# Group-norm reciprocal root: ScalarE square root, VectorE reciprocal and one Newton step in place of the integer trick and three Newton steps

**Trace summary.** How to read it: one execution, slowest core, us unless ns; L and a number is a source line. 1 busy time by engine, 2 the same in 40 slices (tenths; PEclk the granted TensorE clock), 3 DMA queues, 4 the chain that set the end, 5 groups by cost and what they waited for, 6 DMA issues and landing times.

```text
span 228.5 us, 3674 instructions; the slowest of 8 cores (224.1 to 228.5 us)
## 1 busy us (share of the span) xinstructions
PE 214.1 (94%) x1359; PEld 138.2 (60%) x1359; DVE 177.9 (78%) x285; ACT 106.9 (47%) x198; POOL 134.3 (59%) x81
## 2 busy tenths in 40 slices
PE   8989999999999899999999989999788799999992
PEld 8974665756445353546534645634334599999992
DVE  1472688999998999999995889979746776978542
ACT  2043322645534484536875684565405345556101
POOL 8970828069999569996699996090000043728700
PEclk9999999999999999999999999999998868888887
DMA  6830788521442000000000000000000000001012
GB/s 131 265 113 23 157 211 227 158 57 24 103 106 48 4 1 0 3 0 3 4 0 1 3 0 3 0 3 0 0 0 0 0 4 0 3 0 49 22 39 79
DMA packets 8162, 10.54 MB, mean 46 GB/s; under 512 B 2832, under 2 KB 4880, under 8 KB 8144
## 3 DMA queue, kind: packets, MB, share of 16 engines
q1 hardware_dynamic: 6496, 7.35, 12.2%
q0 software_dynamic: 1072, 2.89, 5.2%
q10 hardware_dynamic: 576, 0.07, 0.2%
HBM read 2.89 MB, written 1.05 MB: 17 GB/s over the span
## 4 chain that ended last, share of the span: by engine, by line
PE 72%; DVE 17%; DMA 4%; issue 3%; ACT 2%; SPq 0%; DVEq 0%; ACTq 0%
PE pv L498 12%; PE st L468 12%; PE work L519 10%; PE pv L480 10%; DVE mpart L776 8%; PE work L613 6%; DVE acc L926 4%; PE work L621 3%; DMA y<-in_x 3%; PE work L571 3%; PE work L550 3%; PE work L584 2%; PE st L458 2%; PE pv L444 2%; PE work L525 1%
## 5 line engine op out<-in xcount | busy, mean ns | idle before, releaser
L654 ACT ACTIVATE probs<-st 128x512 f32<-128x512 f32 x144 | 77.9, 608 | 50.7 <-PE st L468 38.2
L776 DVE TENSOR_REDUCE mpart<-work 128x1 f32<-128x512 f32 x128 | 78.9, 676 | 4.5 <-PE work L519 4.4
L750 POOL TENSOR_TENSOR acc<-acc,probs 128x1024 f32<-128x1024 f32 x28 | 68.9, 2481 | 1.7
L468 PE MATMUL st<-qs,ks 128*128 128x512 f32 x128 | 48.7, 434 | 0.4 <-DMA qs<-mrow 0.3
L519 PE MATMUL work<-ks,qs 128*128 128x512 f32 x128 | 46.7, 427 | 1.1 <-DVE mpart L776 0.6
L468 PEld LDWEIGHTS st<-qs,ks 128*128 128x128 f32 x128 | 23.1, 188 | 23.5 <-ACT probs L654 15.9
L760 POOL TENSOR_TENSOR acc<-probs 128x1024 f32<-128x1024 f32 x4 | 10.5, 2626 | 42.0 <-ACT ks L656 42.0
L519 PEld LDWEIGHTS work<-ks,qs 128*128 128x128 f32 x128 | 23.2, 188 | 18.7 <-DVE mpart L776 14.1
L750 POOL TENSOR_TENSOR acc<-probs 128x1024 f32<-128x1024 f32 x8 | 19.9, 2503 | 24.6 <-ACT probs L654 24.6
L480 PE MATMUL pv<-probs,vt 128*32 128x512 f32 x256 | 33.0, 602 | 0.0
L926 DVE TENSOR_TENSOR acc<-acc,probs 128x1024 f32<-128x1024 f32 x20 | 32.5, 1648 | 0.6
(11 more groups left out here) (88 smaller groups left out, 240.8 us busy)
## 6 DMA issues: line engine op xcount, KB each, us to landing
y<-in_x SPq DMA_DIRECT2D x4, 256.0 KB, 5.7
qs<-part_hi SPq DMA_DIRECT2D x16, 64.0 KB, 2.0
qs<-part_lo SPq DMA_DIRECT2D x16, 64.0 KB, 2.0
ks<-attn POOLq DMA_DIRECT2D x8, 128.0 KB, 3.7
qs<-attn SPq DMA_DIRECT2D x16, 64.0 KB, 2.0
out<-attn SPq DMA_DIRECT2D x4, 256.0 KB, 2.2
ks<-part_lo POOLq DMA_DIRECT2D x7, 128.0 KB, 4.1
wqkv<-in_qkv_wT SPq DMA_DIRECT2D x1, 768.0 KB, 9.3
```

What stands on the lines that cost most here:

```text
L468: mm(bank, ks[g][:, j, blk * P:(blk + 1) * P], qs[g][:, c, j, :], start=True, stop=True).then_inc(s_st, 1)
L654: last = nc.scalar.activation(probs[:, n % PRING, part], bank, ACT.Exp)
L750: pool.tensor_tensor(a, first, probs[:, n % PRING, :], ALU.add).then_inc(s_addp, 1)
L776: last = dve.reduce_max(mpart[:, TB * j + tb, half:half + 1], bank, AX.X)
```

**Timings so far.**

| what | value |
|---|---|
| time, median of 3 runs | 228.18 us (227.72 to 235.49) |
| the profiled execution's own time | 230.27 us |
| its span, slowest core (core 4) | 228.5 us |
| spans of the eight cores | 224.1 to 228.5 us |
| mean granted TensorE clock, core 0 and core 4 | 0.992 and 0.947 |
| busy share of the span: TensorE, VectorE, GpSimd, ScalarE | 94%, 78%, 59%, 47% |
| chain that ended last, by engine: TensorE, VectorE, DMA | 72%, 17%, 4% |
| scaling of the biases on ScalarE, L706, 128x4 | 0.20 us |

**Task.**

```python
# layer 0 (8 heads of 32 channels, 32 groups)
mu, var = g.mean(-1), g.var(-1)                  # g: 8 channels x 1024 positions
h = (g - mu) * rsqrt(var + 1e-5) * gn_w + gn_b
qkv = qkv_w @ h + qkv_b
w = softmax((q * scale).T @ (k * scale));  a = w @ v
x = x + proj_w @ a + proj_b
# layer 1 (1 head, q and k of 32 channels, v of 256)
q, k, v = Wq @ x, Wk @ x, Wv @ x
out = gamma * (v @ softmax(q.T @ k).T) + x
```

**Modification.** VectorE no longer guesses the reciprocal root by integer arithmetic on the bits of the variance. ScalarE reads G2's bank, takes the square root of the variance into a new tile `std`, and raises a new semaphore; VectorE waits for it and takes the reciprocal. One Newton step follows where there were three. The square root is an activation function that the kernel did not use before; the others are Identity, Copy and Exp.

```diff
-NEWTON = 3
+NEWTON = 1
...
+        std = sb("std", [P, KT])
...
+        s_std = sem("s_std")
...
             def use_entry(e):
                 what = e[0]
                 if what == "H":
+                    wait_filled(act, ("G2",))
+                    nc.scalar.activation(std[:, :], work[:, place[("G2",)] % WORK_BANKS, 0:KT], ACT.Sqrt).then_inc(s_std, 1)
                     wait_used(act, ("G2",))
...
             def affine(bank):
 
                 var = bank[:, 0:KT]
+                dve.wait_ge(s_std, 1)
+                dve.reciprocal(rstd[:, :], std[:, :]).then_inc(s_rsqrt, 1)
                 dve.tensor_scalar(half_var[:, :], var, -0.5, None, ALU.mult).then_inc(s_rsqrt, 1)
-                dve.tensor_scalar(rstd[:, :].bitcast(I32), var.bitcast(I32), -0.5, float(0x5F3759DF), ALU.mult,
-                                  ALU.add).then_inc(s_rsqrt, 1)
                 for i in range(NEWTON):
```

More of the change, by code:

```diff
@@ L25 @@
 F32R = mybir.dt.float32r
-I32 = mybir.dt.int32
 ACT = mybir.ActivationFunctionType
```

**Estimate beforehand.** The prediction took TensorE's filler products, ending at 17.13 us, to bound the start, not VectorE's Newton steps. Normalisation changes had no effect on the end; the exponentials' table reload added 0.6: 228.2 + 0.6 = 228.8 us, range 227.5 to 230.2.

**After the run.** New time over old: 1.0134, so slower.

| | before | after |
|---|---|---|
| time, median | 228.12 us (227.72 to 235.49, 6 executions) | 231.87 us (230.14 to 236.74, 6 executions) |
| ratio after to before | | 1.0134, 95% interval 1.0072 to 1.0196 |
| span of the slowest core in the profile | 228.5 us | 230.0 us |
| busy time of TensorE, VectorE, ScalarE on that core | 214.1, 177.9, 106.9 us | 214.8, 179.3, 109.7 us |

The kernel became slower by 1.3%, some 3 us. The ratio leaves out executions in a second, slower state, in which the cores of one die or of both show a lower granted clock; the medians are over all six.

The account below looks back on a forecast made before the run.

Parts of the forecast that it names:

- The reload forecast at 0.6 us: Ahead of the first exponential, behind the copy ending at 42.38 us: exponentials' table load of 1.28 us, 0.6 us on the path.
- The slack of 0.8 us for the normalisation: Before the first product of queries and keys: h's first half ends about 16.3 us, TensorE's fillers at 17.13 us.
- a table load behind the weights' scaling: On ScalarE from 13.1 to 14.4 us: the square root's load; 1.64 us later, 1.16 saved, h begins 0.5 us later.
- Two Newton steps less, 1.16 us: VectorE's normalisation: two steps of 0.58 us each removed, with no effect on the end because the fillers set the start.
- strongest way to slower: Both loads fully on the path (2.6 us), late h 0.5 us, gap costs clock: 235.3 us; slower by over 2% 0.03.
- a price of the gap: In the slower case, the gap costs granted clock as between cores 0 and 4 (0.992 and 0.947), 4.0 us of span.

**Why the prediction missed.**

**The main cause of the outcome.** The square root evicts the exponentials' table from ScalarE, and the table comes back in front of the first exponential, where ScalarE has no time to spare. The load runs from 42.43 to 43.71 us between a copy that ends at 42.41 and an exponential that begins at 43.72. TensorE waits 1.1 us for that exponential, VectorE 1.21 us for TensorE, and the next block of value products comes 1.2 us late. On cores at equal clock the kernel after took 1.3 to 1.5 us longer than before, about half of the measured 3 us; the other half goes with the granted clock, below. With that load moved alone to 28.6 us, where ScalarE sat idle, cores took the time of before at equal clock (224.3 us at 0.991, before 224.3, after 225.7); with an unread square root put alone into the kernel before, they took the time of after (225.7).

**The reload forecast at 0.6 us, since VectorE would have maxima in hand.** This is the term of the sum that was mis-sized: it measured 1.2 to 1.5 us. The place was right, ahead of the first exponential behind the third copy of values, and so was the mechanism, TensorE's scores waiting for their banks. VectorE did have work in hand, 1.86 us of it, which lasted to 44.42 us and so just over TensorE's stop, which ended at 44.37. But TensorE then ran two scores by key first (0.99 us), and the next maximum could begin only at 45.63, so VectorE stood still for 1.21 us. It is the pacing engine of that stretch: in the kernel before it ran sixteen maxima without a gap, for 9.64 us. So nearly the whole load landed on the path: 1.2 us in the trace, 1.3 to 1.5 us on cores at equal clock. With that, the sum would have been 229.5 to 229.7 us, still inside the forecast range; what took the time out of it is the granted clock, below.

**The slack of 0.8 us for the normalisation, of which a table load behind the weights' scaling, less two Newton steps, would use 0.5 us.** The sizes were right where the weights landed as assumed: on a core of the kernel after where their scaling ended at 12.94 us (forecast 13.11), h began at 15.82 (forecast 16.0), and the first product came at 16.97 us without a wait. On the slowest core after it held by luck, as the scaling ended at 11.93 us there; the fillers still set the first product, at 17.15 us. It did not hold on every core, since the step was sized on one: the scaling ended at 13.11 us on the profiled core before, but between 11.50 and 14.06 us over the eight. After, four cores whose weights landed late kept TensorE waiting 0.33 to 0.68 us for h. With only the exponentials' table moved, two cores waited 1.03 and 1.13 us, and their spans were 1.2 and 1.3 us longer than those of two cores at the same clock that did not wait (223.9 against 222.7 and 225.3 against 224.0). With both tables loaded early no core waited. So the second cost is real on such cores, and whether the slowest core is one of them is chance; in none of the profiled executions was it. With only the exponentials' table moved, the median spans at equal clock were within 0.2 us of before.

**Two Newton steps less, 1.16 us, that don't reach the end.** Right: with both new loads hidden, h began at 14.85 us on the slowest core, the first product still at 17.0 us or later, and the spans at equal clock were 222.9 us as before (0.998 to 1.000) and at the other clocks within 0.3 us of it.

**The range, 227.5 to 230.2 us.** It gave the granted clock no room; the forecast counted the clock only as a price of the gap, in its strongest way to slower. The gap cost none in its stretch: the clock stayed at 1.00 from 43 to 52 us on all eight cores. The two cores of before that this price was read from, 0 and 4, were both granted 0.99 up to 180 us and parted only behind it (0.96 and 0.79 from 200 to 229 us). The clock of that last stage moves the time by more than the change does. Before, single cores took 222.9 us at a mean clock of 1.00 and 228.7 us at 0.947, and the slowest of eight is timed. In the first comparison most executions before took near 228.0 us. Their clocks were not taken, but it is the time that goes with a slowest core at 0.983 (a later execution of 227.95 us had 226.0 us of span at that clock); most after took over 231 us, with the slowest core at 0.945 to 0.951. Of the measured 3 us, then, 1.3 to 1.5 us are the reload, with the late h of some cores in it. The rest goes with the clock that the executions were granted. Whether the change has a part in that stays open: the kernel after had every core at 0.98 or more in 3 of 20 executions and before in 18 of 57, but with both tables loaded early, at the time of before for equal clock, it was 5 of 26. In one comparison before had it in 7 of 10 executions and the kernel after in none of 7.

The Trainium skill's page "ScalarE: Activation LUTs", section "What ACT_TABLE_LOAD costs", gives 1283 ns for the load and with a drain about 2.66 us for a switch. The load agrees (1.28 us); a second part does not show here, as the load began 0.02 us behind the copy and the exponential 0.01 us behind the load, and the measurement decides.

**What to carry to other kernels.**

A function that is new to ScalarE had two prices here: its own table load, and the reload of the table that it evicted, which landed where that table was next used. Look there for idle time on ScalarE, and if there is none put a tiny activation of the returning function into an earlier gap: here one moved load gave back the 1.3 to 1.5 us. An engine's work in hand covers a stop only until it runs out, so count it against the moment at which its feeder next delivers, not against the stop alone: here 1.86 us of maxima outlasted TensorE's stop, and VectorE still stood for 1.21 us. And read the slack of a start-up step on all cores, not on the one that the profile shows.

**What the runs showed of the hardware.**

Identity and Copy needed no load of their own: between the square root's load at 11.95 us and the one at 42.43 us ScalarE ran h, the parts of queries and keys and three copies of values. The Trainium skill's page "ScalarE: Activation LUTs", section "Table sets: the hidden batching unit", says that cheap functions stand in every set, and this trace agrees.

A stop of about 1.1 us left TensorE's granted clock at 1.00 from 43 to 52 us. With two more loads and a stop of 4.13 us it fell to 0.50, so 3.0 us of ScalarE's time cost 4.0 to 4.7 us at the fourth copy of values. On the slowest core it was back at 0.95 in the slice from 55 to 56 us, after TensorE had been busy all through 49 to 55 us. The Trainium skill's page "TensorE: Matmul & The Clock Gate", section "What's actually happening", says that the throttled state is the default and that activity releases it; this run agrees.

In the last stage the granted clock differs from core to core in one execution: from 200 to 229 us it was 0.97 on one core of the profile after and 0.81 on the slowest. What decides it, the runs do not show.
